# Attention heads in two halves of the rows, with the normalisations on ScalarE

**Profile.** The page is one execution under the profiler, slowest core; times in us unless marked ns, Lnnn a source line. Parts: engine busy times, 40 slices in busy tenths (PEclk is TensorE's granted clock), DMA queues, the critical chain, the costliest instruction groups (busy, mean ns, idle before and its releaser), DMA issues.

```text
span 453.9 us, 12381 instructions
## 1 busy us (share of the span) xinstructions
PE 361.8 (80%) x4283; PEld 317.2 (70%) x4283; DVE 297.1 (65%) x856; ACT 221.9 (49%) x508; POOL 241.1 (53%) x351
## 2 busy tenths in 40 slices
PE   2443698989999899999989831699999999999600
PEld 1332487878778787778878620699999999999600
DVE  6742568898888889878867533355555555555557
ACT  2112155565655566466655510256555555555244
POOL 2835513242375674746565877056666665665600
PEclk9999999999999999999998965699999999999955
DMA  4979999999587875769671231533432333331078
GB/s 139 338 243 148 329 246 211 282 234 274 114 200 160 191 161 119 184 135 206 106 137 38 83 96 48 130 95 90 123 103 82 107 104 88 112 112 47 23 286 269
DMA packets 80259, 70.26 MB, mean 155 GB/s; under 512 B 6365, under 2 KB 68071, under 8 KB 80208
## 3 DMA queue, kind: packets, MB, share of 16 engines
q1 hardware_dynamic: 75600, 61.20, 54.1%
q0 software_dynamic: 4608, 8.40, 5.9%
HBM read 31.50 MB, written 39.26 MB: 156 GB/s over the span
## 4 chain that ended last, share of the span: by engine, by line
PE 34%; issue 27%; POOL 22%; DMA 7%; DVE 5%; SPq 3%; ACT 1%; POOLq 1%; DVEq 0%
PE bank L1387 15%; POOL slots_d L594 12%; PE bank L1351 4%; PE bank L1352 4%; PE bank L1353 4%; DMA rows<-result_d 2%; PE bank L1361 2%; DMA q_stack_d<-qp 2%; POOL kp L511 1%; POOL vare L580 1%; DVE xnA L833 1%; POOL rstdA L497 1%; DMA k_stack_d<-kp 1%; POOL rstd L583 1%; POOL qp L516 1%
## 5 line engine op out<-in xcount | busy, mean ns | idle before, releaser
L643 POOL DMA_INDIRECT result_d<-rows x80 | 78.5, 982 | 55.2 <-issue 54.9
L889 DVE TENSOR_REDUCE mr<-bank 128x4 f32<-128x512 f32 x128 | 87.2, 683 | 24.1 <-PE bank L1210 22.7
L699 ACT ACTIVATE pr<-bank 128x512 f32<-128x512 f32 x128 | 75.2, 596 | 41.0 <-PE bank L1225 40.7
L1387 PE MATMUL bank<-w,v_all 128*128 128x128 f32 x640 | 77.6, 275 | 0.0
L1387 PEld LDWEIGHTS bank<-w,v_all 128*128 128x128 f32 x640 | 74.7, 192 | 0.0
L594 POOL DMA_INDIRECT slots_d<-rows,slot x64 | 65.3, 1020 | 17.1 <-issue 16.8
L1224 PE MATMUL bank<-qs,ks 96*128 96x128 bf16 x512 | 69.0, 221 | 1.4 <-issue 1.4
L1225 PE MATMUL bank<-nT,pick 96*128 96x128 bf16 x512 | 68.9, 220 | 0.0
L1096 DVE SCALAR_TENSOR_TENSOR v_all<-bank,v_all 128x512 f32<-128x512 f32 x80 | 54.6, 690 | 21.9 <-ACT v_all L780 20.9
L780 ACT ACTIVATE v_all<-bank 128x512 f32<-128x512 f32 x80 | 47.9, 598 | 17.1 <-PE bank L1353 12.9
L1210 PE MATMUL bank<-ks,qs 96*128 96x128 bf16 x512 | 51.8, 228 | 3.5 <-DVE mr L889 2.2
(11 more groups left out here) (133 smaller groups left out, 673.6 us busy)
## 6 DMA issues: line engine op xcount, KB each, us to landing
slots_d<-empty SPq DMA_DIRECT2D x40, 264.0 KB, 7.2
qs<-q_stack_d SPq DMA_DIRECT2D x16, 384.0 KB, 5.8
ks<-k_stack_d SPq DMA_DIRECT2D x16, 384.0 KB, 7.7
rows<-slots_d SPq DMA_DIRECT2D x40, 132.0 KB, 2.9
result_d<-zeros SPq DMA_DIRECT2D x8, 512.0 KB
k_stack_d<-kp SPq DMA_DIRECT2D x8, 384.0 KB, 8.0
q_stack_d<-qp SPq DMA_DIRECT2D x8, 384.0 KB
w<-in_L_ffn_c_fc SPq DMA_DIRECT2D x9, 256.0 KB, 2.7
```

What stands on the lines that cost most here:

```text
L643: pool.indirect_dma_start(result_d, bass.IndirectOffsetOnAxis(ap=br[v % (2 * NCH)][:, t, D:D + 1].bitcast(I32), axis=0), ys[v % NCH][:, t, ...
L699: act.activation(pr[c][:], bank[2 + c % 2][:], ACT.Exp, scale=SCALE).then_inc(s["ex"], 1)
L889: dve.tensor_reduce(mr[b.base % 2][:, HC * c:HC * c + HC], bank[c % 2][:].rearrange("p (h k) -> p h k", h=HC), AX.X, ALU.max).then_inc(s[" ...
L1387: mm = pe.matmul(bank[6 + i][:, t * D:(t + 1) * D], sq[i][:, f * CH + t * P:f * CH + (t + 1) * P], w2[w][:, f * D:(f + 1) * D], start=f == ...
```

**Timings so far.**

- median of 3 runs: 455.46 us (454.39 to 456.23)
- the profiled execution: its own time: 455.69 us
- its span: 453.9 us
- busy, share of the span: PE 80%, PEld 70%, DVE 65%, ACT 49%, POOL 53%
- attention steps: about 50 to 262 us
- experts' stage: about 285 to 430 us
- scatters to `slots_d` (L594): 64, busy 65.3 us, idle before them 17.1 us
- DMA: 70.26 MB moved, mean 155 GB/s

**Computes.**

```python
x = x + xattn(layernorm(x), ctx, ctx)          # x, ctx: (32, 128, 128) float32
#   Q = q @ Wq + bq; K = k @ Wk + bk; V = v @ Wv + bv
#   attn = softmax(Qh @ Kh^T / sqrt(8)), out = (attn @ Vh) @ Wo + bo
x = x + ffn(layernorm(x))                      # N = 4096 rows, E = 8, TOP_K = 2, F = 512
#   top_idx = top_k(xf @ w_g.T, 2); each expert takes its first 1280 rows
#   square(relu(buf @ c_fc)) @ c_proj, summed with softmax of the two logits
```

**Modification.** Each head's 48 stacked rows now lie either in partitions 0 to 47 (even heads) or 64 to 111 (odd heads), two heads in the same columns, and nothing is padded. A matmul of the scores addresses its half alone. The matmuls for the maxima of a later sequence are put between the two of a head for the exp, with a head of the other half. Transposes and other matmuls over all rows are gathered in two groups of a step, with one semaphore each. ScalarE does both normalisations as `x * rstd + (-mean * rstd)`, with two more small operations on GpSimd, and copies V from PSUM directly beside its ones; the bias of V is carried through Wo into the output's bias once. The context's turn back, the output rows, the residual and the logits each come a step later or more, so the pipeline runs two steps longer, and the counting units move to later steps.

```diff
-    KC = 96
+    HALF = P // 2
+    KC = HALF + KR
-    COUNT_STEPS = (9, 13, 17, 21, 25, 27, 30, 32, 33, 34)
+    COUNT_STEPS = (9, 13, 17, 21, 25, 28, 32, 34, 35, 36)
...
-            for j in range(-2, B + 4):
+            for j in range(-2, B + 6):
...
+        def head_rows(h):
+            return slice(h % 2 * HALF, h % 2 * HALF + KR)
+        def heads_for_max(c):
+            return [2 * HC * (c // 2) + 2 * i + 1 - c % 2 for i in range(HC)]
...
-                    sp.dma_start(tiles[i][0:KR, :].rearrange("r (h q) -> r h q", h=H),
-                                 stack[g, :, :, cols].rearrange("t (d h) q -> (t d) h q", d=DH)
-                                 ).then_inc(got[i], 16)
+                    halves_of_stack = stack[g, :, :, cols].rearrange("t (d h two) q -> two (t d) h q", d=DH, two=2)
+                    for odd in range(2):
+                        sp.dma_start(tiles[i][head_rows(odd), :].rearrange("r (h q) -> r h q", h=H // 2),
+                                     halves_of_stack[odd]).then_inc(got[i], 16)
...
-                pool.tensor_copy(va[b.base % 2][:, :, 0:DH],
-                                 v_all[:, bass.ds(b.times(1), 1), :].rearrange("p o (h d) -> p (o h) d", d=DH)
-                                 ).then_inc(s["va_in"], 1)
...
+                pool.tensor_scalar(minus[:], mv[:, 0:1], -1.0, None, ALU.mult).then_inc(s["minus_done"], 1)
+                pool.tensor_tensor(shift[:], minus[:], rstd[:], ALU.mult).then_inc(s["shift_done"], 1)
...
+            def norm(g):                                   # ScalarE
+                for t in range(G):
+                    act.activation(xnA[:, t, :], xr[:, G * g.base + t, :], ACT.Identity, bias=shiftA[:, t:t + 1],
+                                   scale=rstdA[:, t:t + 1]).then_inc(s["xnA_done"], 1)
+            def normed(b):
+                act.activation(rows[:, b.base, 0:D], xr[:, b.base, :], ACT.Identity, bias=shift[:], scale=rstd[:]
+                               ).then_inc(s["xs_done"], 1)
+            def v_rows(g):
+                act.copy(va[g.base % 4][:, :, :, 0:DH], bank[6][:].rearrange("p (t h d) -> p t h d", t=G, h=H)
+                         ).then_inc(s["v_out"], 1)
...
-            def scores_for_max(b, c):                      # TensorE
-                for h in range(HC):
-                    cols = head_cols(b, HC * c + h)
-                    mm = pe.matmul(bank[c % 2][:, h * S:(h + 1) * S], q_[:, cols], k_[:, cols],
-                                   start=True, stop=True)
-            def scores_for_exp(b, c):
-                for h, head in enumerate(heads_of(c)):
-                    pe.matmul(to, k_[:, cols], q_[:, cols], start=True, stop=False)
-                    mm = pe.matmul(to, pick[:, head, :], nT[b.base % 4][:], start=False, stop=True)
+            def scores(j, c):
+                b, a = j, j + 2
+                if live(b):
+                    need(pe, s["ex"], b.times(4, c - 1))
+                if live(a):
+                    need(pe, s["mx"], a.times(4, c - 1))
+                for h in range(HC):
+                    if live(b):
+                        pe.matmul(to, k_[rows_, cols], q_[rows_, cols], start=True, stop=False)
+                    if live(a):
+                        mm = pe.matmul(bank[c % 2][:, out_cols], q_[head_rows(other), head_cols(a, other)],
+                                       k_[head_rows(other), head_cols(a, other)], start=True, stop=True)
+                    if live(b):
+                        mm = pe.matmul(to, pick[rows_, head // 2, :], nT[b.base % 4][rows_, :], start=False, stop=True)
...
+            def turn_group(j):
+                maxima, context, normal = j + 1, j + (-2), j + (-4)
+                    mm = pe.transpose(bank[7][:, 256:384], rows[:, normal.base, 0:D], ident[:])
+                    mm = pe.transpose(bank[7][:, 0:S // 2].bitcast(BF16), high[maxima.base % 2], identb[:])
+                    mm = pe.transpose(bank[7][:, 128:256], cn[:], ident[:])
+            def back_group(j):
+                out_, back, choice = j + (-2), j + (-1), j + (-4)
+                    mm = pe.matmul(bank[5][:, 384:384 + E], xsT[:], wgT[:], start=True, stop=True)
+                    mm = pe.matmul(bank[5][:, 256:384], cnT[:], wo_s[:], start=True, stop=True)
+                        mm = pe.transpose(bank[5][:, c * S:(c + 1) * S], avs[:, c * S:(c + 1) * S], ident[:])
...
             def step(j):                                   # TensorE, the new order
+                scores(j, 0)
+                scores(j, 1)
+                if live(last):
+                    times_v(last, 2)
+                    times_v(last, 3)
+                turn_group(j)
...
+                scores(j, 2)
+                scores(j, 3)
                 if live(now):
                     times_v(now, 0)
                     times_v(now, 1)
+                back_group(j)
```

More of the change, by code:

```diff
@@ L138, in xattn_moe_kernel @@
         c_in = sb("c_in", [P, G, D])
-        v_all = sb("v_all", [P, B, D])
+        va = [sb(f"va{i}", [P, G, H, VW]) for i in range(4)]
         stA = sb("stA", [P, G, 6])
@@ L199, in xattn_moe_kernel @@
         bTl = [sb(f"bTl{i}", [P, CH], F32R) for i in range(2)]
-        room = v_all[:].rearrange("p b d -> p (b d)").rearrange("p (i c) -> p i c", i=4)
-        hr = [room[:, i] for i in range(2)]
-        sq = [room[:, 2 + i] for i in range(2)]
+        HALL = G * H * VW // 2
+        vat = [t[:].rearrange("p g h w -> p (g h w)") for t in va]
+        hr = [vat[0][:, i * HALL:(i + 1) * HALL] for i in range(2)]
+        sq = [vat[1][:, i * HALL:(i + 1) * HALL] for i in range(2)]
+        assert HALL == NF * CH
         HB = NF * CH // 2
@@ L494, in deviations @@
                 pool.tensor_scalar(vareA[:], mvA[:, :, 1], EPS, None, ALU.add).then_inc(s["vareA_done"], 1)
+                need(pool, s["shiftA_done"], g.times(1))
+                pool.tensor_scalar(minusA[:], mvA[:, :, 0], -1.0, None, ALU.mult).then_inc(s["minusA_done"], 1)
                 pool.wait_ge(s["vareA_done"], g.times(1, 1))
@@ L497, in deviations @@
                 pool.tensor_tensor(rstdA[:], vareA[:], mhalf[:], ALU.pow).then_inc(s["rstdA_done"], 1)
+                pool.wait_ge(s["rstdA_done"], g.times(1, 1))
+                pool.wait_ge(s["minusA_done"], g.times(1, 1))
+                pool.tensor_tensor(shiftA[:], minusA[:], rstdA[:], ALU.mult).then_inc(s["shiftA_done"], 1)
             def add_bias(g):
@@ L519, in _ @@
             deviations(first)
-            add_bias(first)
+            pool.wait_ge(s["v_in"], 32)
+            pool.tensor_copy(bv_rep[:], bv_col[:].to_broadcast([P, P])).then_inc(s["bv_spread"], 1)
             deviations(second)
@@ L529, in _ @@
             third_k(first)
-            for t in (qs[2], ks[2]):
-                pool.memset(t[:].bitcast(U32), 0).then_inc(s["zeroed3"], 1)
             third_q(first)
+            add_bias(first)
             add_bias(second)
@@ L535, in _ @@
             third_q(second)
[L536 to L539, removed]
+            for odd in range(2):
+                for part in range(3):
+                    pool.wait_ge(s["pick_made"], 3 * odd + part)
+                    pool.affine_select(out=pick[:], in_=pick[:], compare_op=ALU.not_equal, fill=-1.0,
+                                       base=-HALF * odd - H // 2 * part, pattern=[[-1, H // 2], [0, S]],
+                                       channel_multiplier=1).then_inc(s["pick_made"], 1)
             deviations(At(2))
@@ L583, in deviation @@
                 pool.tensor_tensor(rstd[:], vare[:], mhalf[:, 0:1], ALU.pow).then_inc(s["rstd_done"], 1)
+                pool.wait_ge(s["rstd_done"], b.times(1, 1))
+                pool.wait_ge(s["minus_done"], b.times(1, 1))
+                pool.tensor_tensor(shift[:], minus[:], rstd[:], ALU.mult).then_inc(s["shift_done"], 1)
             def scatter_unit(q, rows_):
@@ L687, in _ @@
             act.copy(wgT[:], bank[7][:, 0:E]).then_inc(s["wgT_out"], 1)
-            for part in (x_turned, second_k, first_q, second_q):
+            for part in (norm, second_k, v_rows, x_turned, first_q, second_q):
                 part(first)
-            for part in (ctx_turned, first_k, x_turned, second_k, first_q, second_q):
+            norm(second)
+            for part in (ctx_turned, first_k, second_k, v_rows, x_turned, first_q, second_q):
                 part(second)
@@ L699, in exps, with maxima_out, context_out, normed_out @@
                 act.activation(pr[c][:], bank[2 + c % 2][:], ACT.Exp, scale=SCALE).then_inc(s["ex"], 1)
-            def maxima_out(b):
+            def maxima_out(j):
+                b = j + 1
                 if not live(b):
                     return
-                act.wait_ge(s["nT_ps"], b.times(1, 1))
-                i = b.base % 4
+                act.wait_ge(s["turned"], j.base + 2)
                 need(act, s["s2"], b.times(4, -12))
[L707 to L711, removed]
```

(203 more changed lines are left out.)

145 lines of the change are left out of this document (46 added, 99 removed).

**Estimate beforehand.** The prediction took PE to bound the attention steps, closely followed by DVE. Saving 0.9 us in some 31 steps gave 455.5 - 28 + 9, about 436.5 us, 8 times in 10 between 424 and 454.

**After the run.** The kernel now needs 4.7% less time.

The changed kernel takes 436.29 us, the median of 5 runs (432.37 to 439.89), against 455.46 us before. The ratio is 0.9532, with a 95% interval of 0.9488 to 0.9576. Ratios here leave disturbed executions out, so they can differ a little from the ratio of two medians. The profiled execution took 439.49 us with a span of 437.7 us, 16.2 us less than the one before.

What follows compares the result with a forecast made beforehand.

Steps and rivals of the forecast that it cites:

- The main cause: Score matmuls on TensorE: a maxima's matmul runs beside one of the other two, saving a third of 2.6 us, 0.9 us a step.
- The step: Attention steps: from 6.4 us to 5.5 us each, with PE, DVE and ACT all near 5 us of work plus waits.
- The step that failed: Attention steps: both normalisations and V's copy leave VectorE for ScalarE, about 0.8 us a step, leaving VectorE 4.7 us.
- The term given back at the end: After the last full step: router results come two steps deeper, so the last sixteen scatters begin later, costing about 4 us.
- The term for the DMA engines: First ten steps: DMA engines are already busy all the time (share 1.05), so these steps gain 5 us less.
- The two wrong terms: The tail's deeper scatters, about 4 us given back, and the first ten steps' busy DMA engines, another 5 us.
- The way to the other side: Halves don't overlap on PE, steps stay at 6.4 us, only the deeper tail remains: 459.5 us; slower by over 0.5%: 0.10.

**Why the prediction was right in its sum, and which of its terms were not.**

**The main cause holds.** The gain is the overlap of the two halves of the rows on TensorE. The forecast was that a maxima's matmul runs beside one of the other two and takes 0.9 us off a step. On the timeline a chunk of twelve matmuls starts within 0.41 us instead of 0.61, which is 0.8 us in the four chunks of a step if nothing else waits. With the maxima's heads put into the same half as their neighbours, and nothing else changed, the matmuls went one by one again and the kernel took 453 to 488 us. With the normalisations on VectorE in both, the kernel took 0.9992 of the time before without the overlap (459.57 us) and 0.9462 with it (429.96 us).

**The step came out as forecast, 5.55 us against 5.5, but its parts were others.** The forecast gave all 0.9 us to TensorE's overlap. Where the clock was full, the rest of the change (order, groups, deeper pipeline, rows without padding, V's copy on ScalarE; which of them was not tried singly) shortened four steps from 27.15 to 24.36 us, 0.7 us a step, and the overlap took off another 0.4 us (22.91, normalisations on VectorE) or 0.6 us (from 24.28 to 22.04, on ScalarE). These sum to 1.1 to 1.3 us, more than the 0.9 us that all steps gained on average. Over twelve steps in the middle, from the 11th copy of the turned maxima to the 23rd, the changed kernel took 70.2 us instead of 81.4, 0.94 us a step, since TensorE waited and the clock dipped there. The first share doesn't show in the time of the kernel without the overlap. There TensorE, busy 39.84 of 40 us, ran two long stretches at half its rate, with its matmuls 0.107 us apart: the first four steps took 30.0 us and the last four 33.4, where four such steps take about 24 and 21 us at the full clock. That is some 18 us lost, and the work behind the last step took 10.6 us more than before, against 22 us gained in 31 steps at 0.7 us. So the overlap is worth more in the kernel's time than in a full-clock step: in the profiles with it the low clock took less of the run, too. Why the low clock lasted so much longer in the kernels without the overlap isn't settled. Nor is it shown to be all: three executions without the overlap had a mean granted clock like the kernel before's, and took 452 to 460 us.

**The step that failed: what VectorE's relief is good for.** The prediction took the move of both normalisations to ScalarE, some 0.7 us a step off VectorE, as part of what lets the step fall. With them back on VectorE the kernel took 429.96 us, no more than the 436.29 us with them on ScalarE; the intervals of the two overlap (0.9404 to 0.952 and 0.9488 to 0.9576 of the time before), so that the move costs time isn't shown, only that it brings none. In a good stretch it shortened four steps at full clock by 0.9 us, but over twelve steps in the middle the kernel with it took 70.2 us and the one without 68.9. The trace shows what took the gain away. ScalarE waited 1.07 us for the last of GpSimd's operations, one of those that the move adds, did four normalisations in 1.65 us, and the next exp came behind them, so TensorE waited 1.15 us and was busy only 0.90 of 2 us; after that the granted clock was at its lower level for most of 4 us. The four steps up to there took 24.9 instead of 22.0 us, 1.1 us of it in the step with the low clock. The same wait and dip stand in the profile with four scatters put ahead. (The kernel before has a dip too, behind 236 us, so they are not the move's alone.) Behind the last step the work took 39.3 us instead of 33.2. Two things lengthen it, and either does so alone. Where the granted clock fell 10 us after the last copy of the maxima in both, it took 37.2 us with the normalisations on ScalarE and four scatters put ahead, and 33.2 with them on VectorE. With them on VectorE, but without the overlap and with the clock low from 30 us before that copy, it took 38.4. In the changed kernel the clock fell about 4 us after the copy.

**The term given back at the end was mis-sized.** The prediction had 4 us for the router's results coming two steps deeper; 11.5 us were measured from the last copy of the maxima to the last scatter (27.8 to 39.3 us). With the normalisations on VectorE it was 5.4 us (33.2), so most of the miss comes with the move and not with the depth. The sixteen scatters themselves take as long as before, 22.0 us from the first issue to the last one's end (22.3 before); they begin 18.2 us after that copy instead of 6.5. Putting four of them ahead of the operations they queue behind brought the last one only 2.1 us nearer and the kernel nothing (436.59 us), since the later ones still wait for a chain of dependent turns.

**The term for the DMA engines was wrong.** The first ten steps were to gain 5 us less in all. They gained as much as the others: ten steps took 55.9 us instead of 65.4, 0.95 us a step, against 0.91 over all 31, with the DMA share at 1.06 from 70 to 110 us. A share near 1 didn't mean here that TensorE waits for the DMA engines: the loads are made two pairs ahead, and between 53 and 110 us none of TensorE's waits in the profile ends with a DMA.

**That the number is so near is luck.** The two wrong terms, 7.5 us too little and 5 us too much, nearly cancel, and leave the sum 2.5 us short. The profiled execution, in which they were measured, took 439.49 us, 3.0 us above the forecast; the median lies 3.2 us below that execution, and so within 0.3 us of 436.5. The way to the other side was the halves not overlapping, steps that stay at 6.4 us, a tail of 4 us and so 459.5 us. The kernel without the overlap, normalisations on VectorE, took 459.57 us, but by another way: its steps took 6.1 us at the full clock, its tail was 10.6 us longer than before, and the half-rate stretches took the rest. With the normalisations on ScalarE and no overlap it took 481.74 us (453 to 488), a time to which the forecast named no way.

**What to carry to other kernels.**

Matmuls that contract 48 rows can be put into different halves of the partitions, alternating and with outputs in different banks, and run side by side; here this is worth 0.2 us in a chunk of 0.6, and 5% of the kernel. In the profiles more than half of that 5% is time in which the kernel without the overlap ran longer at half rate (18 of 34 us). Moving work off a co-limiting engine has to be tried by itself: the move of the normalisations shortened some steps and still brought nothing, because it put small dependent operations ahead of the exps that TensorE waits for, and into the chain that sets the tail. In a deeper pipeline, look first at what the last few steps hand to a serial engine.

**What the runs showed of the hardware.**

TensorE's clock spreads the times of kernels that keep it full. Without the overlap and with the normalisations on VectorE, TensorE was busy 24 of 24 us from 226 to 250 us, and the granted clock stayed at 0.50 (1.2 GHz) all that time; busy alone didn't bring it back. In the 4 us from 216 to 220 us, just before it fell, TensorE was busy 1.74 and 1.83 of 2 us. Executions of the two kernels without the overlap lay 35 and 40 us apart, against 4 us with the overlap and the normalisations on VectorE.

The granted clock of the profile doesn't show all of it. In that kernel it reads 1.00 from 60 to 76 us, yet its matmuls are at half rate, as they are in every profile for some time from about 58 us or a little earlier (until 60.4 us before, 65.4 us in the changed kernel, 77.4 us here, 88.6 us without the overlap and with the normalisations on ScalarE). From PE's timeline of this kernel:

```profile
74.30 0.31 PE L1239 MATMUL bank<-qs,ks 48*128 48x128 bf16 x1
74.41 0.31 PE L1243 MATMUL bank<-ks,qs 48*128 48x128 bf16 x1
74.51 0.31 PE L1248 MATMUL bank<-nT,pick 48*128 48x128 bf16 x1
```

They start 0.107 us apart and last 0.31 us instead of 0.22. The Trainium skill, page "TensorE: Matmul & The Clock Gate", section "Wait — 56ns, not 53.3ns?", gives 106.7 ns from start to start at the low clock and 55.6 ns at the full one for 128 columns; the trace agrees with both.
